# Attention output normalised after a regrouping by transfers, and the last output products moved into the first feed-forward frame

## The edit

Each quad's sums and values are moved out of OR by transfers: the sums to a 64 x 32 tile, whose reciprocal is stored to DRAM and read back spread over 64 rows; the values straight to feature rows. VectorE then multiplies two quads at once. The turns OT and OB are gone. The value weights interleave values and ones. WO moves to steps 12 and 15; in the tail it is made at the end of feed-forward frame 0, its first half before the last down product, its second half after it. The first Gelu moves into the tail frame, and the slots of frame 0 are laid out anew.

```diff
@@ turns_of
-    if not first:
-        steps[3] += [("OT", -1, 2)]
-        steps[7] += [("OT", -1, 3)]
-        steps[8] += [("OB", -1, 0)]
-        steps[9] += [("OB", -1, 1)]
-        steps[10] += [("WO", -1, 0)]
-        steps[11] += [("WO", -1, 1)]
-        steps[11] += [("OT", 0, 0)]
-        steps[15] += [("OT", 0, 1)]
+    if not first:
+        steps[12] += [("WO", -1, 0)]
+        steps[12 if tail else 15] += [("WO", -1, 1)]
@@ SyncE
+            def regroup(b, q):
+                alone(sp, pv_evac, b * QUADS + (q + 1))
+                at = slice(64 * (q % 2), 64 * (q % 2) + 64)
+                sp.dma_start(RCI[:, q, :], OR[1:P:32, q % 2, :]).then_inc(sums_moved[q], 16)
+                sp.dma_start(NUM[at, q // 2, :], OR[0:P:2, q % 2, :]).then_inc(values_moved[q], 16)
+            def store_recip(b, q):
+                alone(sp, recip_ready, b * QUADS + (q + 1))
+                sp.dma_start(recip_rows[q, :, :], RC[:, q, :]).then_inc(recip_stored[q], 16)
+            def spread_recip(b, q):
+                at = slice(64 * (q % 2), 64 * (q % 2) + 64)
+                alone(sp, recip_stored[q], b * 16 + 16)
+                sp.dma_start(RB[at, q // 2, :], recip_rows[q, :, :].unsqueeze(1).to_broadcast([4, HD, S]))\
+                    .then_inc(recip_spread[q], 16)
@@ SyncE, frame
+                    for at, what in ((11, regroup), (12, store_recip), (13, spread_recip)):
+                        ago = s - at
+                        if ago % 4 == 0 and -16 < ago <= 4:
+                            q, bb = (ago // 4) % 4, b - (1 if ago < 0 else 0)
+                            if (kind != "first" or ago >= 0) and (kind != "tail" or ago < 0):
+                                what(bb, q)
+                    if kind == "tail" and s == 5:
+                        sp.wait_ge(ffn["w1_lo"], W_CHUNKS)
+                        sp.dma_start(WRAW[:, :], w2_0).then_inc(s_w2raw, 16)
...
-            sp.wait_ge(ffn["w1_lo"], W_CHUNKS)
-            sp.dma_start(WRAW[:, :], w2_0).then_inc(s_w2raw, 16)
             sp.wait_ge(pv_done, 16 * B)
             sp.dma_start(B2_0, b2_0.partition_broadcast(P)).then_inc(s_s5raw, 16)
@@ GpSimd, feed-forward frame 0
-                    pool.wait_ge(misc_free, ALL_TURNS)
+                    for q in (2, 3):
+                        pool.wait_ge(sums_moved[q], 16 * B)
+                        pool.wait_ge(values_moved[q], 16 * B)
                     state_inputs()
@@ ScalarE, frame (hidden(f, layer, ft) is the two Gelus of one tile)
+                    if kind == "tail" and s == LAG:
+                        act.wait_ge(pv_done, 16 * B - 2)
+                        hidden(0, 0, 0)
...
+                        if kind != "first":
+                            act.wait_ge(sums_moved[(q + 2) % 4], 16 * b)
+                            act.wait_ge(values_moved[(q + 2) % 4], 16 * b)
                         a.activation(OR[:, q % 2, :], PV, ACT.Copy).then_inc(pv_evac, 1)
@@ VectorE
+            def recip(b, q):
+                dve.wait_ge(sums_moved[q], 16 * b + 16)
+                v.reciprocal(RC[:, q, :], RCI[:, q, :]).then_inc(recip_ready, 1)
+            def normalise(b, o):
+                for q in (2 * o, 2 * o + 1):
+                    dve.wait_ge(values_moved[q], 16 * b + 16)
+                    dve.wait_ge(recip_spread[q], 16 * b + 16)
+                v.tensor_tensor(OF[:, o, :], NUM[:, o, :], RB[:, o, :], ALU.mult).then_inc(of_ready, 1)
@@ VectorE, frame
+                    if kind != "tail" and s == 12:
+                        recip(b, 0)
+                    if kind != "first" and s in (0, 4, 8):
+                        recip(b - 1, 1 + s // 4)
+                    if kind != "first" and s in (3, 11):
+                        normalise(b - 1, s // 8)
@@ VectorE, tail_hook(ft), called after the low part of tile ft of frame 0
+                if ft == 2:
+                    recip(B - 1, 3)
+                if ft == 6:
+                    normalise(B - 1, 1)
@@ VectorE, end of frame 0, behind the residual and the next statistics
+                    for one in TAIL[12][0:]:
+                        turn(*one)
+                    dve.wait_ge(misc_free, ALL_TURNS)
@@ TensorE
+            def tail_slot(ft):
+                if ft == 0:
+                    up(0, 0, 2)
+                if ft in (1, 3, 4, 5):
+                    down(0, 0, max(ft - 2, 0))
+                if 2 <= ft <= 4:
+                    up(0, 0, ft + 1)
+                if ft == 5:
+                    transpose_norm(norm_next(0, False), ffn["t_full"])
+                if ft >= 6:
+                    up(0, 0, ft)
+                    down(0, 0, ft - 2)
+                if ft == 6:
+                    pe.wait_ge(s5_inputs, 1)
+                    for k in range(KT):
+                        op = nc.tensor.transpose(MISC[:, k * P:(k + 1) * P], BB[:, k * P:(k + 1) * P], IDENT[:, :])
+                    op.then_inc(s5["bb_t"], 1)
@@ TensorE, end of frame 0
                 down(f, layer, FT - 2)
+                if isinstance(f, int) and f == 0:
+                    pe.wait_ge(s5["bbt"], 1)
+                    turn(*TAIL[12][0])
                 down(f, layer, FT - 1)
+                if isinstance(f, int) and f == 0:
+                    turn(*TAIL[12][1])
```

More of the change, by code:

```diff
@@ L135, in cond_seq_kernel @@
 def cond_seq_kernel(nc, x, vecs, cond, wmod, bgate, wqkv, bv, wo, bo, w1_0, w2_0, b2_0,
-                    b_st, b_sw, c_st, w1_1, w2_1, b2_1, out):
+                    b_st, b_sw, c_st, w1_1, w2_1, b2_1, out, recip_rows):
     ctx = ExitStack()
@@ L177, in cond_seq_kernel @@
         NEGMX = sb("NEGMX", [16, QUADS, 2, P], F32R)
-        RC = sb("RC", [P, 16])
+        RCI = sb("RCI", [64, QUADS, 32])
+        RC = sb("RC", [64, QUADS, 32])
+        RB = sb("RB", [P, KT, S])
         ONE_ROW = sb("ONE_ROW", [P, 1])
@@ L192, in cond_seq_kernel @@
         OR = AO[:, 3072:4096].rearrange("p (s t) -> p s t", s=2)
-        OTK = AO[:, 4096:5120].rearrange("p (t n) -> p t n", t=TT)
+        NUM = AO[:, 4096:5120].rearrange("p (k t) -> p k t", k=KT)
         OF = AO[:, 5120:6144].rearrange("p (k t) -> p k t", k=KT)
@@ L278, in cond_seq_kernel @@
         va_ready = sem("va_ready")
-        rc_ready = sem("rc_ready")
+        sums_moved = [sem(f"sums_moved{q}") for q in range(QUADS)]
+        values_moved = [sem(f"values_moved{q}") for q in range(QUADS)]
+        recip_ready = sem("recip_ready")
+        recip_stored = [sem(f"recip_stored{q}") for q in range(QUADS)]
+        recip_spread = [sem(f"recip_spread{q}") for q in range(QUADS)]
+        of_ready = sem("of_ready")
         x_bias = sem("x_bias")
@@ L550, in _ @@
             affine(0, M_SCALE0, M_SHIFT0, "ln1_w", "ln1_b").then_inc(ab_ready, 1)
-            g.memset(VA[:, :, :, :, HD:2 * HD].rearrange("p o t h d -> p (o t h) d"), 1.0).then_inc(const_ready, 1)
+            g.memset(VA[:, :, :, :, 1:2 * HD:2].rearrange("p o t h d -> p (o t h) d"), 1.0).then_inc(const_ready, 1)
             def dup_turn(t, what, o):
@@ L563, in va_fill @@
                 for tt in range(TT):
-                    op = g.tensor_copy(VA[:, o, tt, :, 0:HD],
+                    op = g.tensor_copy(VA[:, o, tt, :, 0:2 * HD:2],
                                        VS[:, tt, o * P:(o + 1) * P].rearrange("p (h d) -> p h d", h=8))
@@ L863, in turn @@
                     a.activation(NEGMX[:, i, 0, :], at_bank[0:16, 0:P], ACT.Copy, scale=-1.0).then_inc(mx_hi, 1)
-                if what == "OB":
-                    act.wait_ge(misc_full, t + 1)
-                    a.activation(OF[:, i, :], at_bank, ACT.Copy).then_inc(misc_free, 1)
             act.wait_ge(ab_ready, 1)
@@ L891, in exps, with hidden @@
                     a.activation(PTV[:, kt, j, :], bank[4 + j % 2], ACT.Exp, scale=SCALE).then_inc(exp_done, 1)
+            def hidden(f, layer, ft):
+                act.wait_ge(ffn["up_full"], FT * f + (ft + 1))
+                if positive(f) or ft >= 2:
+                    act.wait_ge(ffn["h_lo"], FT * f + (ft - 1))
+                func, b1 = ((ACT.Gelu, "b1_0"), (ACT.Gelu_apprx_tanh, "b1_1"))[layer]
+                a.activation(HF[:, ft % 2, :], bank[UP_BANK + ft % 2], func, bias=vec(b1, ft))
+                if positive(f):
+                    if ft < FT - 1:
+                        act.wait_ge(ffn["down_ft"], (FT - 1) * f + (ft + 2 - FT))
+                    else:
+                        act.wait_ge(ffn["down_full"], 2 * f)
+                a.activation(HH[:, ft, :], bank[UP_BANK + ft % 2], func, bias=vec(b1, ft)).then_inc(ffn["h_hi"], 1)
             def xnf_out(f, layer):
@@ L934, in _ @@
             frame(B, "tail")
[L937 to L942, removed]
             def ffn_frame(f, layer, with_s5, with_next, next_s5):
@@ L948, in ffn_frame @@
                 for ft in range(FT):
[L949 to L962, removed]
+                    if not (isinstance(f, int) and f == 0 and ft == 0):
+                        hidden(f, layer, ft)
```

(23 more changed lines are left out.)

## The program it belongs to

```python
scores = jnp.einsum('bhqd,bhkd->bhqk', q, k) / math.sqrt(hd)     # 16 heads of 16
attn = jax.nn.softmax(scores, axis=-1)
out = jnp.einsum('bhqk,bhkd->bhqd', attn, v)
out = out.transpose(0, 2, 1, 3).reshape(B, S, D)
x = residual + (out @ wo + bo)
# then: layer norm, modulation, h = gelu(xn @ w1 + b1), x = x + h @ w2 + b2
```

## Baseline

| what | value |
| --- | --- |
| median of 3 runs | 528.53 us (525.99 to 532.18) |
| the profiled execution | 527.13 us, span 525.3 us |
| TensorE busy | 477.9 us, 91% of the span |
| VectorE, ScalarE, GpSimd busy | 383.5 us, 294.0 us, 154.6 us |
| chain that ended last | TensorE 69%, VectorE 11%, ScalarE 6%, DMA 4%, issue 4% |

### Its profile

How to read it: one execution, slowest core, us unless ns; L and a number is a source line. 1 busy time by engine, 2 the same in 40 slices (tenths; PEclk the granted TensorE clock), 3 DMA queues, 4 the chain that set the end, 5 groups by cost and what they waited for, 6 DMA issues and landing times.

```text
span 525.3 us, 8765 instructions
## 1 busy us (share of the span) xinstructions
PE 477.9 (91%) x2866; PEld 315.7 (60%) x2866; DVE 383.5 (73%) x615; ACT 294.0 (56%) x513; POOL 154.6 (29%) x337
## 2 busy tenths in 40 slices
PE   4788799899998999999988799999999889999996
PEld 3455344334543454433423399798989678898985
DVE  3277788988788786888776454899998998847433
ACT  2323567667475664777677534745555753444351
POOL 4126476301003010475751032503122143122100
PEclk9989999999997999999999999999999989999999
DMA  8945126332143321434202230010101001101011
GB/s 311 257 115 121 43 42 149 94 67 49 52 81 81 72 49 42 81 83 82 41 2 82 57 154 2 2 41 0 40 1 41 0 2 41 41 1 40 0 40 41
DMA packets 18384, 33.35 MB, mean 63 GB/s; under 512 B 2096, under 2 KB 7856, under 8 KB 17584
## 3 DMA queue, kind: packets, MB, share of 16 engines
q1 hardware_dynamic: 18352, 32.94, 24.9%
HBM read 11.70 MB, written 2.10 MB: 26 GB/s over the span
## 4 chain that ended last, share of the span: by engine, by line
PE 69%; DVE 11%; ACT 6%; DMA 4%; issue 4%; SPq 3%; POOL 1%; DVEq 0%; ACTq 0%; POOLq 0%
PE bank L1265 47%; PE banks L1265 17%; ACT PT L891 2%; DMA PT<-PT 2%; PE banks L369 2%; DVE MX L1079 2%; PE bank L1338 1%; DVE STAT L344 1%; ACT AO L926 1%; DVE STK L1086 1%; DMA PT<-in_wmod 1%; SPq L421 1%; DMA STK<-STK 1%; PE bank L1342 1%; DVE X L1212 1%
## 5 line engine op out<-in xcount | busy, mean ns | idle before, releaser
L1265 PE MATMUL bank<-STK 128*128 128x256 f32 (+1 forms) x1024 | 203.9, 330 | 16.3 <-ACT PT L891 8.6
L1265 PEld LDWEIGHTS bank<-STK 128*128 128x128 f32 (+1 forms) x1024 | 141.0, 190 | 93.1 <-ACT PT L891 62.7
L891 ACT ACTIVATE PT<-bank 128x512 f32<-128x512 f32 x256 | 139.2, 597 | 59.1 <-PE bank L1265 57.4
L1079 DVE TENSOR_REDUCE MX<-banks 128x2 f32<-128x1024 f32 x128 | 154.9, 1221 | 20.5 <-PE banks L1265 19.7
L1265 PE MATMUL banks<-XN,STK 128*128 128x512 f32 x384 | 102.3, 405 | 1.5 <-ACT STK L960 1.0
L1265 PE MATMUL banks<-STK 64*128 64x512 f32 x256 | 97.3, 472 | 1.4 <-DMA STK<-STK 1.0
L953 ACT ACTIVATE PT<-banks,VEC_SB 128x512 f32<-128x512 f32 x64 | 44.1, 690 | 87.9 <-PE banks L1265 83.6
L1086 DVE TENSOR_TENSOR STK<-PT,STK 128x512 fp32r<-128x512 f32 (+1 forms) x68 | 50.0, 739 | 46.7 <-ACT STK L960 46.5
L1265 PEld LDWEIGHTS banks<-XN,STK 128*128 128x128 f32 x384 | 69.4, 192 | 18.3 <-ACT STK L960 4.5
L1265 PE MATMUL bank<-PT,AO 128*32 128x512 f32 x512 | 69.3, 613 | 0.0
L354 POOL TENSOR_SCALAR VE<-MV 128x4 f32<-128x4 f32 x16 | 7.8, 489 | 158.1 <-DVE MV L348 158.1
(11 more groups left out here) (127 smaller groups left out, 479.4 us busy)
## 6 DMA issues: line engine op xcount, KB each, us to landing
STK<-STK SPq DMA_DIRECT2D x64, 256.0 KB, 4.2
PT<-in_wmod SPq DMA_DIRECT2D x1, 2560.0 KB, 11.8
X<-in_x SPq DMA_DIRECT2D x4, 512.0 KB, 13.2
WRAW<-in_w SPq DMA_DIRECT2D x2, 1024.0 KB, 6.5
PT<-in_w SPq DMA_DIRECT2D x2, 1024.0 KB, 7.3
PT<-PT SPq DMA_DIRECT2D x16, 128.0 KB, 2.3
out_y<-X SPq DMA_DIRECT2D x8, 256.0 KB, 2.2
WRAW<-in_wqkv SPq DMA_DIRECT2D x1, 768.0 KB, 6.3
```

Of the source, the lines that this page charges most:

```text
L891: a.activation(PTV[:, kt, j, :], bank[4 + j % 2], ACT.Exp, scale=SCALE).then_inc(exp_done, 1)
L1079: v.reduce_max(MX[:, (s // 4) % 2, :, (s // 2) % 2, 2 * (s % 2) + half], PS1[:, 2 * half:2 * half + 2, :], AX_X).then_inc(s1_free, 1)
L1265: return nc.tensor.matmul(out_, lhsT, rhs, start=start, stop=stop, skip_group_check=True)
```

## Timing with the edit

Run time went up by 0.78%.

| what | before | after |
| --- | --- | --- |
| median of 20 runs each | 529.05 us (525.72 to 533.09) | 533.73 us (530.10 to 537.54) |
| ratio after to before | | 1.0078, 95% interval 1.0053 to 1.0104 |
| the profiled execution | 527.13 us, span 525.3 us | 533.68 us, span 531.9 us |
| TensorE busy | 477.9 us | 469.9 us |
| mean granted clock of TensorE | 0.982 | 0.968 |

The kernel became slower by 0.8%, about 4 us. TensorE is busy for 8.0 us less and the span of the profiled execution is 6.6 us longer. The last two times cut the span in three. The attention ends 1.1 us earlier. The border, from the end of the attention's last value product to the first up product of feed-forward frame 1, grows from 29.6 to 38.1 us. What follows takes 197.5 us instead of 198.3: -1.1 + 8.5 - 0.8 = +6.6 us.

What follows compares the result with a forecast made beforehand. TensorE was taken to set the pace in the attention. From 528.5 us, 10.5 off there and 4.5 on at the border (5.5 off, waits of about 6 and 4.4 on, 0.7 back) gave 522.5 us, range 515.5 to 529.

Steps and rivals of the forecast that it cites:

- two new waits: At the border: GpSimd's late bias stalls TensorE about 6 us, and the last output product waits about 4.4 us for VectorE.
- 0.7 won back: In the frame after the border: it wins back some 0.7 us behind its own layer norm.
- TensorE sets the pace: Attention: TensorE bounds it, so removing groups of four transposes at 0.44 us each, with their hand-overs, takes 10.5 us off.
- The entry: Start of feed-forward: the Gelu table gap (about 3.3 us) closes, a transpose group goes, first products run faster: 5.5 us off.
- The first wait: Border: SyncE issues the bias inputs behind the last quad's store and spread, delaying the layer norm's scale: about 6 us stall.
- The second wait: Border: the last output product waits for VectorE's residual, statistics, aggregation and first output addition: about 4.4 us.
- way to slower: SyncE's in-order waits delay stack transfers; attention wins only 4 us, border costs 10: 534.5 us; chance of slower 0.09.
- The clock alone: Whole kernel, rival from the experiments: the lower mean clock, 0.968 against 0.982, carries the loss; no chance given.

## Afterwards

### Why the prediction was wrong

The prediction said 522.5 us for a kernel that had taken 528.5, with a range of 515.5 to 529. It measured 533.73 against 529.05, ratio 1.0078 (1.0053 to 1.0104). The sum was: 10.5 us off in the attention, 5.5 off at the entry of the feed-forward stage, two new waits of 6 and 4.4 us, 0.7 won back behind them. These last four make 4.2 us, where the prediction wrote 4.5; the slip is small beside what follows.

**The main cause of the loss is the two new waits at the border, and they were forecast.** The loads that the feed-forward bias needs now stand in SyncE's order behind the last quad's store and spread, so GpSimd's bias starts at 310.17 instead of 303.00 us and TensorE waits 6.6 us, with a stretch at the lower clock behind it; and the last output product waits 3.2 us for an addition that VectorE does behind residual and statistics. With the loads put ahead of the store the kernel takes 526.37 us, with the addition put ahead of the residual 528.44, with both 522.31, which is 0.9836 (0.9758 to 0.9914) of the kernel before. So the change without its two waits is faster than the kernel that it replaces; with them it is slower.

**The step that failed: "TensorE sets the pace" in the attention, so that taking away 21 groups of four transposes at 0.44 us each (9.2 us) and their hand-overs would give 10.5 us there.** It gave next to nothing: the term was wrong in its mechanism. TensorE was busy for nine tenths, but every step has a slot between its two pairs of scores in which the next score waits for an exponential of ScalarE, and most of the transposes lay in those slots. Taking three of four transposes out of each group of the kernel before gave 0.8 us (2.6 less to 1.0 more), where their own time, 24 groups of 0.33 us, would have given 7.9. Putting 19 groups, which nobody reads, back into the changed kernel cost nothing: 532.67 against 533.73 us. What TensorE lost in work it got back as waits: 17.3 us for the exponentials instead of 8.6. The attention ended 1.1 us earlier in the trace, and even that is the balance of other things. A middle frame (one batch's 16 steps) at full clock went from 63.1 to 61.0 us, mostly since the value projections moved from behind the value products into the slots that the output products had left, and their steps take 3.95 us instead of 6.06; an output product now makes another step 6.13 us. The last frame went only from 52.9 to 52.7, since the output products, now one of them behind the value products, cost 1.9 and 1.15 us over a plain step. And 287 to 294 us ran at the lower clock in this trace, about 2.4 us more for the scores, up and value products there than in the trace with the addition first, where they ran at full clock.

**The entry: 5.5 us expected, 5.0 found, and a wait of 1.0 that takes part of it back.** The gap for the first Gelu and its table load did close, and the first products ran at full clock (in the kernel before the mean clock from 295 to 305 us was 0.83): TensorE starts its second pair of up and down products 4.1 us behind the last value product instead of 8.1. But the first down product waited 1.0 us for the second weights, whose load SyncE issued at 288.16 instead of 280.74 us, also behind a store of reciprocals. The prediction had not looked at that load.

**The first wait: 6 us expected, 6.6 found, with a price of its own behind it.** In the 5.9 us after it the mean granted clock was 0.56, so the eight transposes took 1.97 us instead of 1.09 and six products 2.91 instead of 1.64; from the start of the transposes to the end of the next twelve products it is 6.1 us instead of 3.8, a price of 2.3 us. The sum had given nothing for it. With the loads early this stretch ran at full clock, and the gain was 7.5 us for a wait of 6.6. The page "TensorE: Matmul & The Clock Gate" of the Trainium skill, section "Part 1: The HAM clock gate", says that the array is at 1.2 GHz by default and that activity lifts it to 2.4; the traces agree in part. A fall comes with the standstill in each of the three traces that have it, 6.6, 6.8 and 6.4 us long, and is absent there where the loads were early; but another, at 287 us in the changed kernel, follows no wait longer than 1.1 us.

**The second wait: 4.4 us expected, 3.2 found.** Residual, statistics, aggregation and addition took 3.75 us together, and the first began 0.6 us before the end that the profile gives TensorE's last product ahead of the wait. The 0.7 us won back later were 0.8.

Summed up at the border in the traces: 5.0 off, 6.6 + 3.2 + 1.0 of waits and 2.3 of slow clock on, 8.1 of the 8.5 us found. The prediction had 4.9 here. Between the two traces its error is 12.6 us (6.0 less forecast, 6.6 more found), and 9.4 of that lie in the attention, 1.1 us instead of 10.5. Its own way to slower, 534.5 us, came near the time and had the border's cost at 10 us; but its mechanism, transfers of the stacks held back by SyncE's waits, is not what the trace shows: TensorE's waits for the stack transfers are 1.4 us, and 1.0 before.

**The clock alone does not explain the loss, but it carries a part of it.** The mean clock was 0.982 before and 0.968 after, but the executions profiled of the changed kernel and of that with early loads have the same 0.968 and took 533.68 and 527.51 us. Over all executions the mean clock is 0.971 in the changed kernel (20) and 0.979 in the kernel before (25). Where both have executions, at 0.972 to 0.975, the kernel before took 530.6 us in the mean (8 executions) and the changed one 531.9 (6); one common slope through the executions of all kernels leaves 2.7 us between these two at equal clock. So, as an estimate from these, 2 to 3 us of the 4.6 between the means of all their executions go with a lower clock, to which the slow stretch behind the first wait belongs. By the same slope the kernel with both edits is 11.3 us below the changed one at equal clock: what the two edits win does not hang on the execution's clock. The clock also adds to the spread: in the four executions of the kernel with both edits, three at 0.972 to 0.973 took 522.2 to 522.4 us and one at 0.987 took 516.3.

What stays open: how much of the mean clock's fall outside the border, as in the dip at 287 us, belongs to the change. It showed in the changed kernel and in three of its four variants, but not in the one with the addition first. It showed too, as a mean of 0.77 from 285 to 300 us, in the kernel before with three of four transposes taken out, so it does not need the change. No run tested it.

### What to carry to other kernels

An engine that is nine tenths busy need not set the pace. Before counting removed work as time, find the instructions just before and after it: if the one after would then wait for another engine, the work was a filler and is free. Take a few of such groups out, or put some in, and time it. When transfers with waits of their own are added to an engine that issues in order, list what stands behind them in that order and who needs it first; here, moving five loads ahead of one store was worth 7.5 us, and one addition ahead of the residual 4.5.

### What the hardware showed that was not expected

A standstill of TensorE can cost more than its length. 6.6 us idle were followed by 5.9 us at a mean clock of 0.56, and the work behind them took 2.3 us more; in the two other traces with this wait it took 2.5 and 1.3 us more. Behind the shorter wait, of 3.2 us, the clock stayed at its full level in the changed kernel and fell in two of its variants, where the output product took 3.6 and 3.5 us instead of 2.0.

The reciprocals' store, 8 KB to DRAM, took 1.7 us from issue to landing in the median of its 16 (4.4 at most), which is most of its hop in the chain. The Trainium skill's page "DMA: Bandwidth & Descriptors", section "Anatomy of one DMA", has a nearly constant cost of about 2.0 us for a transfer issued by GpSimd; the one measured here, issued by SyncE, was a little below it. The bytes count for little at these sizes: the load of 128 KB that the bias waits for landed 2.05 us after its issue, though the slowest of the five took 3.8. Of the 6.8 us by which the loads were issued later, the store's landing is 1.7; most of the rest is SyncE's wait for the reciprocal.
